# Two depthwise convolutions: every product issued as two products of 64 output rows

### Which function is being tuned?

```python
def _gn(v, G=32, eps=1e-5):
    B_, C_, H_, W_ = v.shape
    g = v.reshape(B_, G, C_ // G, H_, W_)
    m = jnp.mean(g, axis=(2, 3, 4), keepdims=True)
    s = jnp.var(g, axis=(2, 3, 4), keepdims=True)
    return ((g - m) / jnp.sqrt(s + eps)).reshape(v.shape)
...
# layer 0: k is (384, 1, 3, 3), padding 1, one filter per channel
x = x + _L0_conv_ref(_gn(x), L0_conv_k)
# layer 1: w_large is (384, 1, 13, 13), w_small (384, 1, 3, 3)
#   _bn(_dwconv(x, w_large, 6)) + _bn(_dwconv(x, w_small, 1)) + _bn(x), inside on _gn(x)
x = x + _L1_conv_ref(_gn(x), ...)
```

### What does the change do?

Every `matmul` call of both convolutions becomes a loop of two calls. The first has the stationary operand's output columns 0 to 63 and writes partitions 0 to 63 of the PSUM bank, the second has columns 64 to 127 and writes partitions 64 to 127. Both read the same moving operand `rhs`. The small averaging products of the normalisation stay whole.

```diff
+MH = 64
...
-                        ins = nc.tensor.matmul(ps0[j][:].rearrange("p (i w) -> p i w", i=UI)[:, :, c0:c1], lhs, rhs,
-                                               start=n == 0, stop=n == len(order) - 1)
+                        for m in range(0, P, MH):
+                            ins = nc.tensor.matmul(
+                                ps0[j][m:m + MH].rearrange("p (i w) -> p i w", i=UI)[:, :, c0:c1],
+                                lhs[:, m:m + MH], rhs, start=n == 0, stop=n == len(order) - 1)
...
-                        ins = nc.tensor.matmul(sums[:, ks[0]:ks[1], :, us[0]:us[1]], lhs, rhs,
-                                               start=n == 0, stop=n == len(todo) - 1)
+                        for m in range(0, P, MH):
+                            ins = nc.tensor.matmul(sums[m:m + MH, ks[0]:ks[1], :, us[0]:us[1]], lhs[:, m:m + MH], rhs,
+                                                   start=n == 0, stop=n == len(todo) - 1)
```

### What does the profiler show before the change?

The page is one execution under the profiler, slowest core; times in us unless marked ns, Lnnn a source line. Parts: engine busy times, 40 slices in busy tenths (PEclk is TensorE's granted clock), DMA queues, the critical chain, the costliest instruction groups (busy, mean ns, idle before and its releaser), DMA issues.

```text
span 6660.6 us, 79972 instructions
## 1 busy us (share of the span) xinstructions
PE 4895.3 (73%) x21248; PEld 2773.6 (42%) x21248; DVE 3770.2 (57%) x5866; ACT 2966.3 (45%) x3585; POOL 1927.5 (29%) x2580
## 2 busy tenths in 40 slices
PE   3777777767777777777777777777777677777776
PEld 1444444434444444344444444444444344444443
DVE  6555555555655556555555555555555555555553
ACT  2444444444444444445444444444444444444443
POOL 3222233222322232322323323323232233232330
PEclk8888888888888888888888888888888889888888
DMA  6888888888989888888988888988898988888987
GB/s 166 190 198 188 203 192 205 193 191 193 207 190 195 200 198 199 196 198 201 196 202 192 197 190 203 203 196 195 199 203 190 197 195 204 194 197 199 202 181 173
DMA packets 1311974, 1300.75 MB, mean 195 GB/s; under 512 B 148833, under 2 KB 1217409, under 8 KB 1311649
## 3 DMA queue, kind: packets, MB, share of 16 engines
q1 hardware_dynamic: 1171488, 1073.93, 70.1%
q0 software_dynamic: 140160, 224.03, 17.0%
HBM read 416.23 MB, written 269.86 MB: 103 GB/s over the span
## 4 chain that ended last, share of the span: by engine, by line
SPq 29%; issue 22%; DMA 19%; PE 17%; ACT 5%; POOL 4%; DVE 3%; ACTq 0%; POOLq 0%; DVEq 0%
PE ps L912 12%; DMA blk<-n 10%; SPq L326 9%; DMA yrow<-ysum 8%; SPq L354 7%; SPq L339 5%; PE ps L848 5%; SPq L379 4%; SPq L369 3%; POOL small L482 3%; ACT g L551 2%; ACT n L581 2%; DVE n L795 1%; ACT ysum L541 1%; POOL w L420 1%
## 5 line engine op out<-in xcount | busy, mean ns | idle before, releaser
L912 PE MATMUL ps<-blk,wblk 128*128 128x512 f16 (+1 forms) x9216 | 2523.5, 421 | 1636.2 <-ACT ysum L541 1631.2
L912 PEld LDWEIGHTS ps<-blk,wblk 128*128 128x128 f16 x9216 | 1334.2, 148 | 2562.6 <-issue 1109.7
L541 ACT ACTIVATE ysum<-ps,small 128x512 f32<-128x512 f32 x768 | 542.2, 774 | 2824.2 <-DMA yrow<-ysum 2819.3
L848 PE MATMUL ps<-n,w 128*128 128x508 f16 (+1 forms) x6912 | 1556.6, 383 | 31.4 <-DVE n L785 30.2
L551 ACT ACTIVATE g<-xs,small 128x384 f32 (+1 forms) x2048 | 1278.7, 699 | 647.5 <-DVE small L777 636.8
L848 PEld LDWEIGHTS ps<-n,w 128*128 128x128 f16 x6912 | 864.4, 126 | 666.3 <-issue 48.9
L912 PE MATMUL ps<-halo,whalo 96*128 96x384 f16 x4608 | 1101.3, 383 | 0.0
L785 DVE TENSOR_TENSOR n<-g,n 128x1536 f16<-128x1536 f32 x256 | 449.8, 1757 | 1048.4 <-ACT n L565 1048.2
L795 DVE TENSOR_TENSOR n<-g,n 128x768 f16<-128x768 f32 x512 | 769.6, 1549 | 270.5 <-ACT n L581 270.4
L711 DVE SCALAR_TENSOR_TENSOR xs<-ps,small,xs 128x512 f32 (+1 forms) x768 | 560.5, 748 | 563.3 <-PE ps L848 548.2
L420 POOL DMA_DIRECT2D w<-mat x512 | 314.7, 619 | 1887.8 <-PE ps L848 1874.3
(11 more groups left out here) (61 smaller groups left out, 994.6 us busy)
## 6 DMA issues: line engine op xcount, KB each, us to landing
halo<-blk SPq DMA_DIRECT2D x512, 471.9 KB
blk<-n SPq DMA_DIRECT2D x1024, 210.0 KB, 5.4
xs<-in_x_dram SPq DMA_DIRECT2D x768, 256.0 KB, 7.0
yrow<-ysum SPq DMA_DIRECT2D x1024, 192.0 KB, 6.0
out_dram<-xs SPq DMA_DIRECT2D x768, 256.0 KB, 7.8
w<-mat POOLq DMA_DIRECT2D x510, 146.2 KB, 5.9
wblk<-mat POOLq DMA_DIRECT2D x248, 264.0 KB, 7.3
mat<-tab POOLq DMA_DIRECT2D x372, 104.0 KB, 5.2
```

Of the source, the lines that this page charges most:

```text
L541: ins = nc.scalar.activation(ysum[:].rearrange("p k (c n) -> p k c n", c=BC)[:, :, j], ps1[j][:].rearrange("p (k n) -> p k n", k=NBLK), AC ...
L848: ins = nc.tensor.matmul(ps0[j][:].rearrange("p (i w) -> p i w", i=UI)[:, :, c0:c1], lhs, rhs, start=n == 0, stop=n == len(order) - 1)
L912: ins = nc.tensor.matmul(sums[:, ks[0]:ks[1], :, us[0]:us[1]], lhs, rhs, start=n == 0, stop=n == len(todo) - 1)
```

### How long did it take before?

| | before |
|---|---|
| median of 2 runs | 6668.88 us |
| lowest and highest | 6663.59, 6674.16 us |
| profiled execution | 6660.6 us |
| PE (TensorE products) busy | 4895.3 us, 73%, 21248 instructions |
| PEld (weight loads) busy | 2773.6 us, 42%, 21248 instructions |
| DVE (VectorE) busy | 3770.2 us, 57% |
| ACT (ScalarE) busy | 2966.3 us, 45% |
| POOL (GpSimd) busy | 1927.5 us, 29% |
| DMA packets moved | 1300.75 MB, mean 195 GB/s |

### Did it help?

The edit cost 3.0% of the run time.

| | before | after |
|---|---|---|
| median (2 runs each) | 6668.88 us | 6866.38 us |
| lowest and highest | 6663.59, 6674.16 us | 6863.48, 6869.27 us |
| span of the profiled execution | 6660.6 us | 6867.6 us |

The ratio is 1.030, with a 95% interval of 1.0261 to 1.034: 197.5 us slower, or 0.77 us for each of the 256 steps.

What follows compares the result with a forecast made beforehand. TensorE was not taken to bound the kernel alone: it also waits for the evacuation, and SyncE's queue and transfers have larger chain shares. 6669 + about 30 us for issuing gave 6700 us, likely between 6620 and 7500.

Steps and rivals of the forecast that it cites:

- The halves stream side by side: Both convolutions' products: two halves on separate columns were expected to run together, so the step stays at 18.0 us.
- TensorE's time for the products of a step: TensorE at the full clock: 27*0.223 + 36*0.234 + 18*0.195 = 18.0 us, expected to stay.
- opposite case: Halves stream one after the other: 36 us a step, about 9200 us; 42% for slower by over 2%, mostly partial or no overlap.
- A granted clock that might rise, by too little to reach the end: TensorE: a busier array may raise the granted clock, then 0.86 of full, by too little to reach the end.
- 1 us a step for issuing, most of it hidden, at most 44 us let through: TensorE's doubled loads and products: 1 us a step, about 12 ns a product, with 44 us at most reaching the end.
- TensorE's idle time hides most of it, and its 17% of the chain caps the rest: TensorE's 6.4 us a step of waiting for the evacuation hides most issuing; its 17% lets through 0.17*256 = 44 us.

### Why was the prediction right about the products and wrong about the cost?

- **What was predicted.** About 6700 us, with 6620 to 7500 as the range and 42% for slower by over 2%. The kernel took 6866.38 us, inside the range, but past the 2% that was held likeliest. The range reached that far, and most of the 42% was given, for halves that overlap only in part or not at all. They overlapped fully, and the time came from something else, so that it lies in the range is luck.
- **The halves stream side by side: right.** 24 halved products of the second convolution took 2.83 us where 12 whole ones took 2.81; 54 halves of the first took 6.04 us where 27 whole took 6.03. TensorE's time for the products of a step stayed. Its size, put at 18.0 us, was some 1.2 us too high: it divided the length of a row by its count, and the end of a row's last product lies under the next row. From start to start the whole products are 220 ns apart (12 from 3065.34 to 3067.98 us), the side products 168 ns and those of the first convolution 217 ns, which makes 16.8 us. Neither the forecast nor its opposite case turns on the difference. The opposite case, one half after the other at about 9200 us, did not come. The Trainium skill's page TensorEngine Tiling (Array Packing) lists two tiles of 128x64 in "Available Configurations", and under "Key Properties" says that tiles execute independently; the trace agrees.
- **A granted clock that might rise, by too little to reach the end: right.** It was 0.859 of full after and 0.855 before, with TensorE busy for 71% of the span after and 73% before.
- **1 us a step for issuing, most of it hidden, at most 44 us let through: the step that failed.** 0.77 us a step reached the end, 197.5 us in all, over four times the 44 us. The issue of the products cost nothing (54 halves in the time of 27 whole products, above). The extra instructions cost elsewhere, in two places that a sum over products can't hold.
- **Main cause: TensorE's loop body outgrew what it could keep, and its code was fetched anew in every iteration.** Eight steps of 81 products, each with a load, are 1296 instructions, and 2592 when halved (averages and waits come on top). One queue made 379 instruction fetches, 16 before; while the loop ran it made about 12 in each iteration, and in the kernel before none at all. TensorE came some 1.8 us late at each of the 29 returns to the loop's head (53.5 us in all). With the halved products kept and the body cut to four steps, the fetches fell to 26 and the ratio to before from 1.030 to 1.0059: 2.4 of the 3.0 points. The kernel before, with the same short body, stayed at 0.9998. With whole products and a body twice as long it lost 0.71%. How long a body may be lies between the two lengths; no run has one between them. The Trainium skill's page Runtime: NRT & Kernel Launch, in "Instruction fetch mechanics", puts TensorE's instruction memory at 2048 instructions; 1296 and 2592 lie on the two sides of it, and the trace agrees. In the same section the Trainium skill says that a taken branch to a target outside the two pages of 256 instructions then held forces a fetch before execution goes on. For 2592 instructions the trace agrees with that wait; with 1296, also more than two pages, there was no fetch in the loop and no wait at its head, so two pages are not the bound here.
- **Second cause: changing between whole and halved products.** The averages of the normalisation stayed whole. 250 of their 512 loads now waited 0.34 us each, 85.6 us in all, and what hangs on the normalisation waited behind them. VectorE's wait for the averages rose from 647.9 to 902.7 us; part of that comes with the long body, as the kernel before had 730.1 us with a body twice as long. With the short body, halving the averages as well took the ratio from 1.0059 (1.0031 to 1.0087) to 0.9979 (0.9957 to 1.0001), and the waits of the loads were gone. Whole averages among whole products, and halved ones among halved, show no such wait. The Trainium skill's page TensorEngine Tiling (Array Packing), "Key Properties", says that a change of tiling mode drains TensorE; the trace agrees, with 0.34 us at such a change and no such wait when no whole product was left.
- **Slower work of the other engines beside halved products: not the cause.** One group of ScalarE and one of VectorE ran 5 and 6% longer (means of 1714 and 3233 ns for 1636 and 3059) in the kernel with all products halved, averages too, and the short body, and that kernel was as fast as the one before (0.9979).
- **TensorE's idle time hides most of it, and its 17% of the chain caps the rest: wrong.** TensorE waited 6.4 us a step for the evacuation, and that was counted as room. But the evacuation itself waits (2886.1 us) for the transfers of the sums of the step before, which follow from TensorE's own products; so a late product makes the next release late too. That is an argument from the order of the work; what the runs show is how much came through. With the wait at the loop's head taken away by a prefetch hint, which kept 351 fetches, the ratio fell from 1.030 to 1.0158, by 1.4 points or some 95 us (60 us by the times themselves). The wait had been 53.5 us, so at least about the whole of it reached the end, and not 17% of it.
- **Still open.** 1.0% lies between the long body with the hint (1.0158) and the short body (1.0059), both with whole averages. It goes with the long body. Late code in TensorE's own stream is not it: in the trace with the hint TensorE starts at most 0.14 us after what released it, and waits only 3.0 us for nothing known. The longer time stands in its wait for the evacuation (1745.1 us, and 1702.1 with the short body). Whether the traffic of the fetches delays the transfers that the evacuation waits for was not tested.

### What carries over to other kernels?

Here the halving gained nothing either: once both costs were removed, the kernel was as fast as before (0.9979, interval 0.9957 to 1.0001). A change that doubles an engine's instructions is to be costed against its loop body as well as against its instruction rate: look at the instruction queue's count of transfers and at an "issue" wait that comes once an iteration, and shorten the body (or hint the back edge) before giving up the change. Make all products one width where a small one stands at the head of a chain of short dependent instructions. Idle time of an engine that waits in a ring of transfers is not slack by itself, and its share of the chain did not bound here what a late start cost.

### What did the runs show of the hardware?

- Halved loads took longer than whole ones: for the second convolution's `wblk` a mean of 197 ns for 64 columns against 148 ns for 128, and for the first's `w` 165 against 126 ns. The spacing of the products didn't change with them (above).
- A whole averaging product took 265 ns on average between halved products and 214 ns among whole ones; a halved one among halved took 185 ns.
- One group of ScalarE and one of VectorE ran 3 to 9% longer in the kernels with halved products (means of 1691 to 1781 ns for 1636, of 3186 to 3259 ns for 3059), while others (ScalarE's evacuation at 774 ns) did not. With whole products and the long body they stayed at 1634 and 3055 ns, so it comes with the halving and not with the fetches. Why these two and not the others is open.
